# Reading the score stacks one round later, own instruction orders for the first and last rounds, and six DMA writes moved from ScalarE's queue to SyncE's

## The chip, the cores and the metric

The kernel runs on one NeuronCore of a Trainium2 chip. The metric is device time in microseconds (us) for one execution; the core has five engines that each run their own instruction stream in order: TensorE (PE), VectorE (DVE), ScalarE (ACT), GpSimd (POOL) and SyncE (SP, which here only issues DMAs). They meet through semaphores.

## The reference, cut to what matters

Input x is 32 batches of 256 x 128 floats. Four stages follow each other, each with a residual:

```
x = x + attention_a(layernorm(x))      # 16 heads of 8, no mask, head-wise centred correlations
x = x + ffn(layernorm(x))              # rms norm, latent attention with rope and causal mask, then
                                       # a mixture of 4 experts, one expert chosen per row
x = x + attention_b(layernorm(x), W)   # one head, band of 64 each side, repr + relu(...)
x = x + ffn(layernorm(x))              # the same ffn, same weights
```

`attention_a` is `softmax(xc . xc^T) . x` per head, where xc is x less its mean over the rows; the ffn's attention is `softmax(q . k^T / sqrt(8))` with a causal mask. The experts are `W2 . relu(W1 . x + b1) + b2` with 512 hidden units.

## The kernel before, in words

Work is cut into 64 items: items 0 to 31 are the batches in layer 1 (attention_a, then ffn), items 32 to 63 the same batches in layer 2 (attention_b, then ffn). A software pipeline runs over rounds: in round r an engine runs, for each stage, the steps of item r - LAG[stage]. `index` turns a step's name and a round into an item or an expert tile, and `steps` walks a hand-written list of names for each engine: ORDER_A while attention_a items are in the pipeline (I call these the full rounds), ORDER_B afterwards (band rounds). The names in the lists are the steps:

- pre (lag 0): `f_mom`, `f_rstd`, `f_norm` normalise; `xc`, `xc_cp`, `f_h`, `f_r`, `f_m`, `f_l` centre x and split it into three bf16 parts; `hs`, `sh` make the bound that is subtracted; `fw` writes the parts to DRAM in 4 DMAs; `fr` reads them back in 4 DMAs as a stack of six products per head (`f_stack`); `fs` puts the bound's row in with 2 DMAs. `f_nat` and `f_val` (POOL) make the values.
- first (lag 1): `f0` to `f7` are the score matmuls of attention_a, each followed by one exp on ACT; `fpv0/1`, `wtf`, `fot`, `fdiv` weight and normalise; `xmid` (POOL) adds the residual. In band rounds: `bs`, `bmax`, `bexp`, `bpt`, `bra`.
- pro (lag 2): the ffn's norm, `q`, `k`, `v`, and `qk_s`, `qk_h`, `qk_r`, `qk_m`, `qk_l`, the split of q and k; `qkw` writes them to DRAM in 6 DMAs on ACT's queue (the causal terms), `qkr` reads them back in 4 DMAs on SP into `c_stack`, a ring of 3.
- core (lag 4): `cq0` to `cq5` score matmuls whose maxima DVE takes; `mt`, `mc`, `md` transpose the maxima and put them into `c_stack` with 2 DMAs; `ck0` to `ck5` score again with the maxima in, exp on ACT, `csel` (POOL) cuts the causal triangle; `cpv0`.
- post (lag 5): `cpv1`, `cot1`, `at`, `y`, `xm`, `xt`, `lg`, `route`; sort (lag 6): `rank`, `pos`, `scat`, `park`.
- tiles: four items form a group, whose rows are scattered by expert and then run as 11 tiles of 128 rows, up to three a round (slots 0, 1, 2), 176 tiles in all. `tl` (SP) loads a tile's rows and its 578 KB of expert weights after two loads of addresses from the tables `tile_row` and `weight_row`, `tt`, `tx`, `tu`, `tr`, `td`, `ty` are its transpose, up and down projections, `ts` (SP) loads the address again and stores the result. `gl`, `gy`, `keep` collect a finished item.

PE, like every engine, waits in order: a step whose input is late holds all that stand behind it. `banks` gives score matmuls two PSUM tiles (`pair`) and all others four (`side`), in the order of PE's list. On SP the same holds for DMAs: a wait in `fw`, `fr`, `qkr`, `md`, `ts` or `tl` holds all DMAs behind it. The DMA issues of `write` are L377, of `read` L389, of `shift_rows` (`fs`, `md`) L396; `tl` is L441 to L444, `ts` L453 and L454; `mm` is L956 and the transposes are L967 and L1154.

## Time and profile before

| what | us |
|---|---|
| median of 3 runs | 2353.51 (2349.48 to 2363.51) |
| the profiled execution | 2345.58 |
| its span, first to last instruction | 2343.9 |
| PE busy | 1875.4 (80%) |
| DVE, ACT, POOL busy | 1593.8, 1197.5, 1142.7 |

The step `y` of item n stands in round n + 5 and its addition (L858) once in each, so the starts of that instruction mark the rounds. Item 0's is at 167.8 us, item 6's at 374.3 (tiles begin in its round), item 27's at 1144.7 (the end of the full rounds), item 28's at 1171.0, item 60's at 2094.4 and item 63's at 2204.2. So the fill lasts 167.8 us, six full rounds without tiles 34.4 us each, 21 full rounds with tiles 36.7 us each, the band rounds from 1171.0 to 2094.4 us 28.9 us each, and the drain after the last `y` 139.8 us, in which only the last tiles run.

### The profile page before, as it was taken

The numbers are of one execution on the slowest core, as the hardware profiler recorded it, in microseconds if no ns is written. First come the engines' busy times: TensorE is split into PE (matmuls) and PEld (weight loads), VectorE is DVE, ScalarE is ACT, GpSimd is POOL, SyncE is SP. The second block draws the span as 40 slices with busy tenths as digits, with TensorE's granted clock in tenths as the row PEclk, the third lists the DMA queues.
The fourth block names the chain that finished last, engine by engine and source line by source line (L and its number), as shares of the span: only waits on it lengthen the run. The fifth ranks groups of instructions, "written<-read, shape, count | busy, mean of one in ns | idle before, by whom it ended". The sixth has DMA issues, their size and how long they took to land.

```text
span 2343.9 us, 56206 instructions
## 1 busy us (share of the span) xinstructions
PE 1875.4 (80%) x19328; PEld 1272.3 (54%) x19360; DVE 1593.8 (68%) x4837; ACT 1197.5 (51%) x2385; POOL 1142.7 (49%) x1296
## 2 busy tenths in 40 slices
PE   2587779888888888888888888888888888887653
PEld 1244446555555555555566666666565666565542
DVE  2367777767767677777787877777877777775300
ACT  1455456565655656566555555555555545453321
POOL 2233443444545455455455655555555555554412
PEclk9788888999999999999999999999999999998766
DMA  4224445455555455555545554555554544554343
GB/s 132 96 70 140 147 151 184 145 183 158 160 156 153 144 157 150 169 154 148 150 145 152 149 147 144 149 151 146 148 153 143 155 141 137 145 156 147 106 125 100
DMA packets 320056, 339.05 MB, mean 145 GB/s; under 512 B 29584, under 2 KB 269472, under 8 KB 319776
## 3 DMA queue, kind: packets, MB, share of 16 engines
q1 hardware_dynamic: 192800, 268.32, 37.0%
q10 hardware_dynamic: 104448, 50.36, 7.3%
q0 software_dynamic: 22528, 16.79, 4.1%
q8 instruction: 158, 2.59, 0.5%
q14 instruction: 122, 1.00, 0.1%
HBM read 218.65 MB, written 115.87 MB: 143 GB/s over the span
## 4 chain that ended last, share of the span: by engine, by line
PE 48%; DMA 15%; DVE 12%; SPq 11%; ACT 6%; issue 5%; POOL 2%; ACTq 1%; POOLq 0%; DVEq 0%
PE side L956 27%; PE pair L956 14%; DVE maxima L851 6%; DMA f_stack<-shift_f 5%; PE side L967 5%; DMA c_stack<-max_t 4%; SPq L389 3%; ACT probs_c L684 3%; DMA w_tile<-in_experts 3%; DVE xm L870 2%; SPq L377 2%; SPq L396 2%; DMA terms_c<-qk_part_l 2%; ACT probs_f L609 1%; ACTq L377 1%
## 5 line engine op out<-in xcount | busy, mean ns | idle before, releaser
L851 DVE TENSOR_REDUCE maxima<-pair 128x4 f32<-128x1024 f32 (+1 forms) x384 | 463.1, 1218 | 156.6 <-PE pair L956 155.4
L684 ACT ACTIVATE probs_c<-pair 128x1024 f32<-128x1024 f32 x384 | 385.1, 1030 | 148.9 <-PE pair L956 147.6
L556 POOL TENSOR_SCALAR_AFFINE_SELECT probs_c<-probs_c 128x512 f32<-128x512 f32 (+1 forms) x384 | 302.0, 797 | 180.2 <-ACT probs_c L684 180.0
L609 ACT ACTIVATE probs_f<-pair 128x1024 f32<-128x1024 f32 x256 | 254.3, 1021 | 251.9 <-PE pair L956 250.0
L956 PE MATMUL pair<-c_stack 48*128 48x256 bf16 (+3 forms) x4096 | 322.5, 252 | 59.6 <-DMA c_stack<-max_t 48.2
L711 ACT ACTIVATE hidden<-side,w_tile 128x128 f32<-128x128 f32 x704 | 200.6, 370 | 179.2 <-PE side L956 179.2
L587 POOL DMA_INDIRECT whole<-y_by_expert,place x128 | 205.5, 1605 | 113.5 <-DMA y_by_expert<-y_tile 48.8
L956 PEld LDWEIGHTS pair<-c_stack 48*128 48x128 bf16 (+1 forms) x4096 | 164.3, 97 | 168.2 <-DMA c_stack<-max_t 63.8
L956 PE MATMUL side<-probs_c,values_c 128*32 128x256 f32 (+1 forms) x4096 | 212.6, 352 | 30.0 <-POOL probs_c L556 30.0
L956 PE MATMUL pair<-qmask_b,halves_b 64*128 64x256 bf16 (+1 forms) x1536 | 184.4, 320 | 50.3 <-ACT probs_c L684 19.0
L956 PE MATMUL side<-x_tile_t,w_tile 128*128 128x128 f32 x1408 | 217.4, 303 | 8.9 <-ACT x_tile_t L705 8.9
L956 PE MATMUL side<-w_tile,hidden 128*128 128x128 f32 x1408 | 217.5, 303 | 5.9 <-ACT hidden L711 5.8
L956 PEld LDWEIGHTS side<-x_tile_t,w_tile 128*128 128x128 f32 x1408 | 192.7, 212 | 30.9 <-issue 20.5
L934 DVE TENSOR_TENSOR y_tile<-side,w_tile 128x128 f32<-128x128 f32 x176 | 50.8, 289 | 232.7 <-PE side L956 226.0
L956 PEld LDWEIGHTS side<-w_tile,hidden 128*128 128x128 f32 x1408 | 191.5, 211 | 22.4 <-issue 12.4
L577 POOL DMA_INDIRECT rows_by_expert<-xm,place x128 | 131.2, 1025 | 139.6 <-DVE place L903 112.3
L956 PEld LDWEIGHTS side<-probs_c,values_c 128*32 128x32 f32 x4096 | 122.2, 116 | 109.7 <-POOL probs_c L556 37.1
L705 ACT ACTIVATE x_tile_t<-side,col 128x128 f32<-128x128 f32 x176 | 66.1, 375 | 221.5 <-PE side L1154 167.8
L501 POOL TENSOR_TENSOR l_rstd<-l_ve,minus_half 128x2 f32<-128x2 f32 x64 | 44.5, 696 | 272.7 <-DVE l_ve L829 272.7
L956 PE MATMUL pair<-f_stack 49*128 49x256 bf16 x1024 | 98.4, 298 | 87.7 <-DMA f_stack<-shift_f 86.3
L568 POOL TENSOR_TENSOR acc<-x_mid,y 128x256 f32<-128x256 f32 x64 | 53.1, 829 | 166.6 <-DVE y L858 166.6
L956 PE MATMUL side<-probs_f,values_f 128*32 128x256 f32 x2048 | 130.5, 397 | 3.4 <-ACT probs_f L609 3.4
(162 smaller groups left out, 3496.6 us busy)
## 6 DMA issues: line engine op xcount, KB each, us to landing
w_tile<-in_experts SPq DMA_DIRECT2D x176, 578.0 KB
c_stack<-terms_c SPq DMA_DIRECT2D x256, 192.0 KB
f_stack<-terms_f SPq DMA_DIRECT2D x128, 192.0 KB
terms_c<-qk_part_h ACTq DMA_DIRECT2D x128, 192.0 KB
terms_c<-qk_part_m ACTq DMA_DIRECT2D x128, 128.0 KB
x_tile<-rows_by_expert SPq DMA_DIRECT2D x176, 64.0 KB
y_by_expert<-y_tile SPq DMA_DIRECT2D x176, 64.0 KB, 1.8
terms_c<-qk_part_l ACTq DMA_DIRECT2D x128, 64.0 KB
```

What stands on the lines that cost most here:

```text
L377: engine.dma_start(terms[first:first + (times - 1) * step + 1:step, :, :].rearrange("s p t -> p s t"), part(x).unsqueeze(1).to_broadcast([ ...
L389: sp.dma_start(dst[i * HALF:i * HALF + DEEP, which, :, :].rearrange("r j t -> r (j t)"), terms[first[which]:first[which] + TERMS, i * HALF ...
L556: nc.gpsimd.affine_select(block_, block_, [[0, V if part < 2 else 2 * V], [1, P]], ALU.is_ge, zero, base=0, channel_multiplier=-1).then_in ...
L577: nc.gpsimd.indirect_dma_start(rows_d[g % 3], bass.IndirectOffsetOnAxis(ap=place[:, n, c:c + 1], axis=0), xm[:, n % 2, c, :], None).then_i ...
L587: nc.gpsimd.indirect_dma_start(whole[:, n % 2, c, :], None, y_d[g % 3], bass.IndirectOffsetOnAxis(ap=place[:, n, c:c + 1], axis=0), comput ...
L609: nc.scalar.activation(probs_f[:, slot, :, 2 * j:2 * j + 2, :].rearrange("p c i q -> p i c q"), pair(name, n)[:].rearrange("p i (c q) -> p ...
L684: nc.scalar.activation(dst.rearrange("p (j i) q -> p i j q", i=2), pair(name, n)[:].rearrange("p i (j q) -> p i j q", q=w), ACT.Exp).then_ ...
L705: nc.scalar.activation(x_tile_t[:, n % 2, :], side("tt" + name[2], n)[:, 0:P], ACT.Copy, scale=col[:, 1:2]).then_inc(tile_x, 1)
L711: last = nc.scalar.activation(hidden[:, n % 2, j, :], side("tu" + name[2], n)[:, j * P:(j + 1) * P], ACT.Relu, bias=w_tile[:, n % 3, 2 * H ...
L851: nc.vector.reduce_max(maxima[:, c, :].rearrange("p (i j) -> p i j", i=2)[:, :, j:j + nj], ps[:].rearrange("p i (j k) -> p i j k", j=nj), ...
L956: return nc.tensor.matmul(o, lhs_t, rhs, start=start, stop=stop, skip_group_check=over)
L967: last = nc.tensor.transpose(dst[0:rows, c * P:(c + 1) * P], src(c), ident)
```

## The change

Two new stages come in. `fw`, `fr`, `fs` and `f_val` move to stage `stack` (lag 1) and everything from `first` on is one round later (first 2, pro 3, core 5, post 6, sort 7), so there is a whole round between the split of an attention_a item and its scores. `qkr` moves to stage `cstack` (lag 4): it now stands a round after `qkw` and a round before the core. `c_stack` has a ring of 2 instead of 3, `x_in` 4 buffers instead of 3, `z_f`, `xz`, `x_ct`, `x_sq` three instead of two, `z_n` two instead of one, and the terms in DRAM two buffers. `qkw` is issued by SP. `ts` keeps the address that `tl` loaded in a register, instead of loading it again. The 13 loads of weights and constants are issued by ACT at its start instead of by SP. The orders of all engines are new, and there are four sets of them: for rounds below 5, full, band, and from round 64 on.

```
-LAG = {"load": -1, "pre": 0, "first": 1, "pro": 2, "core": 4, "post": 5, "sort": 6, "tile": None, "fetch": None}
+LAG = {"load": -1, "pre": 0, "stack": 1, "first": 2, "pro": 3, "cstack": 4, "core": 5, "post": 6, "sort": 7, "tile": None, "fetch": None}
...
+        ("stack", "fw fr fs f_val"),
+        ("cstack", "qkr"),
...
 ORDER_A = {
...
-    "sp": "xload ts0 tl0 gl md ts1 keep park fw tl1 fr fs ts2 qkr tl2",
+    "sp": "gl fw xload fr ts0 tl0 park md ts1 fs tl1 qkr ts2 keep tl2 qkw",
 }
 ORDER_B = {
...
-    "sp": "gl xload md keep ts0 park tl0 ts1 tl1 ts2 tl2 qkr",
+    "sp": "gl xload park keep md qkr ts0 tl0 ts1 tl1 qkw ts2 tl2",
 }
...
+def phase(r):
+    if r < LAG["core"]:
+        return 0
+    if r - LAG["first"] < B:
+        return 1
+    return 2 if r < N else 3
...
                 elif name == "fw":
                     sp.wait_ge(f_low, n + 1)
-                    if n:
-                        sp.wait_ge(f_stacked[(n - 1) % 2], F_READS * ((n - 1) // 2 + 1))
-                    write(sp, terms_f, F_SLOTS, lambda x: f_parts[x][:], f_written)
+                    if n >= 2:
+                        sp.wait_ge(f_stacked[n % 2], F_READS * (n // 2))
+                    write(sp, terms_f[n % 2], F_SLOTS, lambda x: f_parts[x][:], f_written)
...
+                elif name == "qkw":
+                    sp.wait_ge(qk_low, n + 1)
+                    if n >= 2:
+                        sp.wait_ge(qk_stacked[n % RING], C_READS * (n // RING))
+                    write(sp, terms_c[n % 2][C_FIRST[0]:, :, :], Q_SLOTS, lambda x: qk_parts[x][:, 0, :], qk_written)
+                    write(sp, terms_c[n % 2][C_FIRST[1]:, :, :], K_SLOTS, lambda x: qk_parts[x][:, 1, :], qk_written)
...
-                    row = sp.value_load(tile_row[0:1, g % 3, j:j + 1], min_val=0, max_val=ROWS - P)
+                    row = tile_at.pop(n)
                     sp.dma_start(y_d[g % 3][bass.ds(row, P), :], y_tile[:, n % 3, :]).then_inc(stored[n % 3], 16)
```

Three places show what the tables move. SP's queue in a full round with three tiles, before: the reads `qkr` (L389) stand directly ahead of the third tile's addresses and weights, and nothing of the causal writes is on this queue.

```order
L396 DMA f_stack<-shift_f 1x8x256 x2
L453 TENSOR_LOAD tile_row
L453 ISA x2
L454 ISA
L454 DMA y_by_expert<-y_tile 128x128
L389 DMA c_stack<-terms_c 48x1x2048 x4
L441 TENSOR_LOAD tile_row
L441 ISA x2
L442 TENSOR_LOAD weight_row
L442 ISA x2
L443 ISA
L443 DMA x_tile<-rows_by_expert 128x128
```

The same place in the changed kernel (L421 is `read`, L492 the store of `ts`, L501 `keep`; the weights of the third tile and the six writes follow):

```order
L421 DMA c_stack<-terms_c 48x1x2048 x4
L492 DMA y_by_expert<-y_tile 128x128
L501 DMA layer_out<-whole 128x2x128
L479 TENSOR_LOAD tile_row
L479 ISA x2
L480 TENSOR_LOAD weight_row
L480 ISA x2
L481 ISA
L481 DMA x_tile<-rows_by_expert 128x128
L482 ISA
L482 DMA w_tile<-in_experts 128x1156
```

The reads there are of writes issued a round earlier; the address load of `ts` is gone, and two DMAs come between the reads and the third tile's load.

SP's queue in a band round, before: the reads of `c_stack`, then `gl` and `xload`, then `md`, the two rows of maxima.

```order
L389 DMA c_stack<-terms_c 48x1x2048 x4
L459 DMA whole<-acc_parked 128x256
L406 DMA x_in<-layer_out 128x2x128
L396 DMA c_stack<-max_t 1x8x256 x2
L463 DMA out_x<-whole 128x2x128
```

And changed:

```order
L497 DMA whole<-acc_parked 128x256
L438 DMA x_in<-layer_out 128x2x128
L470 DMA acc_parked<-acc 128x256
L501 DMA out_x<-whole 128x2x128
L428 DMA c_stack<-max_t 1x8x256 x2
L421 DMA c_stack<-terms_c 48x1x2048 x4
```

The rows of maxima now go ahead of the reads instead of behind them.

PE at the start of a full round, before: the first two score steps of attention_a (`f_stack`, x8) stand behind the weighting of `cpv1`, and the third tile's transpose (L1154) comes some twenty rows later.

```order
L956 MATMUL pair<-qmask_b,halves_b 128x2x128 x4
L956 MATMUL pair<-c_stack 128x256 x4
L1154 MATMUL side<-c_sb,x_tile 128x128 x2
L956 MATMUL side<-probs_c,values_c 32x256 x8
L956 MATMUL side<-probs_c,values_c 32x128 x8
L956 MATMUL pair<-f_stack 128x256 x8
```

And changed:

```order
L986 MATMUL pair<-qmask_b,halves_b 128x2x128 x4
L986 MATMUL pair<-c_stack 128x256 x4
L1184 MATMUL side<-c_sb,x_tile 128x128
L986 MATMUL pair<-f_stack 128x256 x4
L986 MATMUL side<-x_tile_t,w_tile 128x128 x4
L1184 MATMUL side<-c_sb,x_tile 128x128 x2
L986 MATMUL pair<-f_stack 128x256 x4
L986 MATMUL side<-probs_c,values_c 32x256 x8
```

The first score step is now the third step of the round, all three transposes of tiles are among the first six, and `cpv1` is the eighth step instead of the fourth.

## Rows read from the trace of the kernel before

**Rows 1.** The page: busy time of the engines, share of the span.

```profile
PE 1875.4 (80%) x19328; PEld 1272.3 (54%) x19360; DVE 1593.8 (68%) x4837; ACT 1197.5 (51%) x2385; POOL 1142.7 (49%) x1296
```

**Rows 2.** Busy time by stretch: a fill round, untiled, tiled, band, drain.

```profile
core 0: us, PE busy (x) PEld busy (x) DVE busy (x) ACT busy (x) POOL busy (x), PEclk, DMA share, GB/s
58.80:87.40 28.60, 14.47 (x128) 8.28 (x128) 10.70 (x41) 11.25 (x17) 7.03 (x8) 0.74 0.25 79
...
167.80:374.30 206.50, 168.75 (x1828) 97.38 (x1824) 155.91 (x454) 112.03 (x168) 90.72 (x114) 0.86 0.44 142
374.30:1144.70 770.40, 661.27 (x7247) 426.61 (x7245) 557.52 (x1653) 460.40 (x834) 374.61 (x435) 0.94 0.54 159
...
1171.00:2094.40 923.40, 788.17 (x8027) 568.95 (x8058) 721.52 (x2231) 475.58 (x1076) 534.04 (x588) 0.96 0.51 147
...
2204.20:2344.00 139.80, 62.20 (x322) 56.10 (x321) 11.06 (x50) 26.59 (x90) 36.97 (x27) 0.65 0.43 117
```

**Rows 3.** PE's waits, 31.5 to 147.5 us: us in total, times, longest.

```profile
PE pair L956 <- DMA f_stack<-shift_f: 44.6, 4, 12.6
```

**Rows 4.** PE's waits, 167.8 to 374.3 us, full rounds without tiles.

```profile
PE side L956 <- POOL probs_c L556: 10.3, 6, 1.8
...
PE pair L956 <- DMA c_stack<-max_t: 3.7, 4, 1.0
```

**Rows 5.** PE's waits, 374.3 to 1144.7 us, full rounds with tiles.

```profile
PE pair L956 <- DMA f_stack<-shift_f: 40.7, 20, 3.9
PE side L967 <- DVE wt_f L791: 21.7, 20, 1.2
...
PE side L1154 <- DMA w_tile<-in_experts: 10.3, 7, 2.3
PE pair L956 <- DMA c_stack<-max_t: 4.9, 2, 3.4
```

**Rows 6.** PE's waits, 1171.0 to 2094.4 us, band rounds.

```profile
PE pair L956 <- DVE maxima L851: 31.1, 61, 0.7
PE pair L956 <- DMA c_stack<-max_t: 30.9, 18, 3.5
PE pair L956 <- ACT probs_c L684: 22.8, 88, 0.5
```

**Rows 7.** PE's waits, 2204.2 to 2344 us, the drain.

```profile
PE side L1154 <- DMA w_tile<-in_experts: 37.0, 12, 5.8
```

**Rows 8.** The chain of waits in a tiled full round: start us, us, what.

```profile
828.80 5.55 DMA terms_c<-qk_part_l
834.37 0.82 SPq L389
...
839.85 6.48 DMA w_tile<-in_experts
```

**Rows 9.** The queue of SP: its waits, 374.3 to 1144.7 us.

```profile
SPq L389 <- DMA terms_c<-qk_part_l: 108.1, 21, 8.8
SPq L453 <- DVE y_tile L934: 73.3, 41, 5.9
SPq L396 <- ACT max_t L671: 65.8, 21, 6.5
```

**Rows 10.** Issue of causal writes on ACT's queue: ns min/median/max.

```profile
L377 ACTq DMA_DIRECT2D terms_c<-qk_part_h x128: 366/397/1967, 75.2 to 2143.0; - x128
L377 ACTq DMA_DIRECT2D terms_c<-qk_part_m x128: 432/512/1712, 75.7 to 2143.5; - x128
L377 ACTq DMA_DIRECT2D terms_c<-qk_part_l x128: 339/530/2077, 76.2 to 2144.0; - x128
```

**Rows 11.** SP's address load for the store of a tile.

```profile
L453 SPq TENSOR_LOAD <-tile_row x176: 262/276/1436, 363.8 to 2319.8; - x176
L453 SPq FUSED_REGOPS  x176: 152/158/180, 364.1 to 2320.1; - x176
```

**Rows 12.** The chain of waits, untiled full round: landing of the maxima.

```profile
231.00 1.78 DMA c_stack<-max_t
```

**Rows 13.** The chain of waits, band round: landing of the maxima.

```profile
1614.75 4.59 DMA c_stack<-max_t
```

**Rows 14.** The chain of waits, untiled full round: POOL's normalising between triangles.

```profile
204.74 1.22 POOL z_n L513
205.96 0.78 POOL z_n L513
```

More of the change, by code:

```diff
@@ L86 @@
 BAND_ONLY = set("f_xz bzt bt bs bmax bexp bpt bra".split())
-ORDER_A = {
[6 rows of a table removed]
-    "pool": "p_rstd f_rstd l_rstd gy scat qk_s acc y_rms csel0 csel1 csel2 f_nat csel3 csel4 f_xz xmid csel5 f_val",
-    "sp": "xload ts0 tl0 gl md ts1 keep park fw tl1 fr fs ts2 qkr tl2",
+ORDER_START = {
[6 rows of a table added]
+    "pool": "csel0 p_rstd f_rstd csel1 f_nat gy f_xz csel2 csel3 y_rms l_rstd acc csel4 scat qk_s csel5 f_val xmid",
+    "sp": "xload ts0 gl tl0 keep ts1 tl1 ts2 fw tl2 md fr fs qkr park qkw",
+}
+ORDER_A = {
[6 rows of a table added]
+    "pool": "p_rstd f_rstd l_rstd f_nat gy qk_s f_xz csel0 y_rms csel1 csel2 scat acc csel3 f_val xmid csel4 csel5",
+    "sp": "gl fw xload fr ts0 tl0 park md ts1 fs tl1 qkr ts2 keep tl2 qkw",
 }
 ORDER_B = {
[5 rows of a table removed]
-    "pool": "p_rstd f_rstd l_rstd gy acc scat y_rms csel0 qk_s csel1 csel2 f_xz xmid csel3 csel4 csel5",
-    "sp": "gl xload md keep ts0 park tl0 ts1 tl1 ts2 tl2 qkr",
-}
[5 rows of a table added]
+    "pool": "p_rstd gy l_rstd f_rstd qk_s f_xz y_rms csel0 acc csel1 csel2 xmid scat csel3 csel4 csel5",
+    "sp": "gl xload park keep md qkr ts0 tl0 ts1 tl1 qkw ts2 tl2",
+}
+ORDER_END = {
[5 rows of a table added]
+    "pool": "f_xz p_rstd l_rstd gy y_rms qk_s csel0 csel1 acc csel2 csel3 xmid scat csel4 csel5 f_rstd",
+    "sp": "md qkr ts0 xload tl0 ts1 tl1 ts2 gl tl2 park keep qkw",
+}
+ORDERS = (ORDER_START, ORDER_A, ORDER_B, ORDER_END)
+def phase(r):
[4 more added lines that the diff above has]
+    return 2 if r < N else 3
 TABLE_ROUND = {last + LAG["sort"]: g for g, last in enumerate(LAST_OF)}
@@ L145, in steps @@
 def steps(engine, r):
-    order = ORDER_A if r - LAG["first"] < B else ORDER_B
-    for name in order[engine].split():
+    for name in ORDERS[phase(r)][engine].split():
         n = index(name, r)
@@ L283, in build @@
         x_mid_d = nc.dram_tensor("layer_1_out", (B, T, D), F32).ap()
-        terms_f, terms_c = (nc.dram_tensor(f"terms_{x}", (n, P, T), BF16).ap() for x, n in (("f", TERMS + 1), ("c", 2 * TERMS)))
+        terms_f, terms_c = ([nc.dram_tensor(f"terms_{x}_{i}", (n, P, T), BF16).ap() for i in range(2)]
+                            for x, n in (("f", TERMS + 1), ("c", 2 * TERMS)))
         rows_d = [nc.dram_tensor(f"rows_by_expert_{i}", (ROWS, D), F32).ap() for i in range(3)]
@@ L415, in step @@
                         sp.wait_ge(scores_f, 2 * G * (n - 1))
-                    read(f_stack[:, n % 2, :, :, :], terms_f, F_FIRST, f_stacked[n % 2])
+                    read(f_stack[:, n % 2, :, :, :], terms_f[n % 2], F_FIRST, f_stacked[n % 2])
                 elif name == "fs":
@@ L425, in step @@
                         sp.wait_ge(scores_k, 6 * (n - RING + 1))
-                    read(c_stack[:, n % RING, :, :, :], terms_c, C_FIRST, qk_stacked[n % RING])
+                    read(c_stack[:, n % RING, :, :, :], terms_c[n % 2], C_FIRST, qk_stacked[n % RING])
                 elif name == "md":
@@ L468, in _ @@
                 shift_rows(dst, minus_b[:], minus_loaded)
-            first = True
+            tile_at = {}
             for r in ROUNDS:
@@ L472, in _ @@
                     step(name, n)
-                if first:
-                    first = False
-                    for dst, src in LOADS:
-                        sp.dma_start(dst, src).then_inc(weights_loaded, 16)
                 if r in CLEAR_AT:
@@ L1011, in step @@
                                 rhs = probs_c0[:, half, h, :] if kc == 0 else probs_c1[:, half, h, :]
-                                last = mm(ps[v * QUAD:(v + 1) * QUAD, kc * P:T], tile(values_c[:, n % RING, :], kc, 2 * half + p, v), rhs,
+                                last = mm(ps[v * QUAD:(v + 1) * QUAD, kc * P:T], tile(values_c[:, n % V_RING, :], kc, 2 * half + p, v), rhs,
                                           start=p + kc == 0, stop=p + kc == 2)
```

105 lines of the change are left out of this document (51 added, 54 removed), and 33 rows, old and new, of tables (ORDER_A, ORDER_B, ORDER_END, ORDER_START).

## The prediction

> **What bounds the kernel now.** I read the busy times first, then the same by stretch, then what PE waited for in each stretch, then the chain of waits and SP's own queue. PE is the fullest engine, 1875.4 us or 80% of the span [rows 1]. By stretch [rows 2] it is busy 28.1 us of each 34.4 us round in the six full rounds without tiles, 31.5 of 36.7 us in the 21 with tiles, and 788 of 923 us in the band rounds; DVE is behind it everywhere (26.5 us of the 36.7). So a round is PE's work plus the holes in PE's row, and only those holes can be won by moving DMAs and reordering: 37.8 us without tiles, 109.1 us with tiles, 135.2 us in the band rounds. The fill is another thing: PE has 14.5 us of work in a fill round of 28.6 us. In the drain it has 62 us of work in 139.8 us.
>
> The holes have names. In the fill PE waits 44.6 us in four waits for the last row of `f_stack` [rows 3]; in tiled full rounds 40.7 us for the same, 1.9 us a round, its largest single wait [rows 5]; in band rounds 30.9 us for the maxima's rows of `c_stack` and 53.9 us for DVE or ACT to free one of the two score tiles [rows 6]; in the drain 37.0 us for tile weights [rows 7]. The chain of waits of a tiled round shows one mechanism behind some of this [rows 8]: the causal writes land 5.55 us after their last issue, SP stands in front of `qkr` for that long, issues the four reads, then the third tile's addresses, and the weights land 6.48 us later, when PE is already there. SP stands at that place for 108.1 us in the 21 rounds, 5.1 us each [rows 9].
>
> **The change, part by part.** Sums are made against the profiled execution, 2345.6 us, which is 7.9 us under the median of the runs shown.
>
> *Attention_a's stack a round earlier than its use.* Before, split, four writes, four reads, two rows and their landing all lay between the split and the next round's first score step. Now a round lies in between. In the fill the four waits of 44.6 us are all of this kind; the longest, 12.6 us, is the first item, for which nothing else can run, and stays. That removes 32.0 us. The bound on the other side: if another 8 us of chain, of the 14.5 us of work in such a round, comes out one after another instead, 24 us. I take **-32**, since PE and ACT are each under half busy there. In tiled full rounds it removes **-40.7**. The writes and the reads are not fewer, they lie beside PE's work.
>
> *One more round.* The pipeline has one stage more ahead of the scores. The added round holds one item's split only, and it runs while the first stack is being written and read. Between 0 and the 14.5 us of a whole fill round; nearer nothing, as only the preparation is in it: **+4**.
>
> *Maxima ahead of the reads.* In a band round the two rows of maxima were issued behind the four reads and took 4.59 us to land [rows 13]; where nothing stood ahead of them they took 1.78 [rows 12]. PE's wait for them is at most 3.5 us, so the 2.8 us between the two landings is most of it. The reads now follow. Waits for these rows sum to 3.7 + 4.9 + 30.9 = 39.5 us in the three stretches [rows 4 to 6]. What may stay: `md` still comes behind a tile's weights of the round before. Between 0 and 39.5; I take **-30**.
>
> *The six writes on SP.* They cost 2 x (0.40 + 0.51 + 0.53) = 2.9 us a round by their medians [rows 10], now on SP and no longer on ACT. ACT is busy 21.9 us of 36.7, so leaving it is worth nothing. SP waits 108.1 + 73.3 + 65.8 = 247.2 us of 770.4 [rows 9], so it works 24.9 us in a tiled round; it gains 2.9 and loses the address loads of `ts`, 0.28 + 0.16 us by 2.75 tiles, 1.2 us [rows 11]: 26.6 us, under PE's 31.5. The wait of 5.1 us in front of `qkr` goes, since its writes are a round old; what is late next on SP is `fr`, which waits for `fw` with only `xload` in between. The cover is the 3.1 us a round that SP stands at `md` and the 3.5 us at stores: the writes cost nothing as long as that 6.6 us holds.
>
> *The third tile's weights.* Its transpose moves from the middle of PE's round to the sixth step, its down projection stays late (40th of 53 steps of the list). From one to the other are 19 of 53 steps, about 12 us of a 34 us round. In between come the store, `keep`, the addresses and the landing: 5.5 us from the first read of `qkr` to the issue of the weights, less its four reads (3.1 us) when SP is through with them in time, about 1 us for store and `keep`, and 6.5 us for the landing [rows 8]: 9.9 us, or 13 if the reads come in between. The bounds are 0 and 1 us over 21 rounds, as against 10.3 us of such waits now [rows 5]. I take half a microsecond a round on top: **+11**.
>
> *POOL's order.* Before, the normalising of z_n, 2.0 us, stood between the causal triangles [rows 14], and PE waited 10.3 us in six untiled rounds for the triangles [rows 4]. It is now early in the list; `xmid` still stands ahead of the last two triangles, but `cpv1` is four steps later on PE. Between 0 and -10: **-6**.
>
> *Drain.* The address load of `ts` stood between the end of a tile and the next load; 11 tiles by 0.44 us [rows 11] is **-5**; the bounds are 0 and -10. *Everything else of the new orders* (which score steps stand side by side, the waits for DVE and ACT of rows 6 and for wt_f of rows 5, 75.6 us in all): I see swaps in both directions and take 0, with bounds of half of it either way, 38 us. The loads of constants on ACT, the buffers and the ring of 2: nothing, as the waits on them are a round old.
>
> Sum: -32 - 40.7 + 4 - 30 + 11 - 6 - 5 = -98.7, so 2345.6 - 98.7 = **2247 us**.
>
> One rule speaks against moving the writes. The row shows that on ACT's queue they land 5.55 us after issue while SP's traffic runs [rows 8]. The Trainium skill (DMA: Bandwidth & Descriptors, "Queues, rings and completion order") says that SP and ACT each own a row of rings on the same 16 DMA engines, and that an engine takes turns between rows with work, a packet at a time. By that rule the writes gave up a turn of their own and now stand behind a tile's weights, and `fw` stands behind them. No row here shows both ways; the second rival is its price.
>
> **Rivals.**
>
> *The holes come back elsewhere.* PE's list is in order, so a step that is no longer late can let PE run into the next late one: wt_f (21.7 us now, [rows 5]), the third tile, DVE's maxima. For it: the waits of rows 6 are many and short, a sign of a tight order. Against: the f_stack wait is one long hole in the round, and DVE has 10 us of slack in it. If three quarters of the 40.7, half of the 30 and a third of the 32 return, the time is 2247 + 30 + 15 + 11 = **2303 us**. Chance 0.18.
>
> *SP becomes the bound, slower than before.* In a full round SP issues `qkw`, `gl`, `fw` and then stands in `fr` until `fw` has landed. If `fw` lands behind the causal writes, that is some 6.5 us instead of a moment, on top of 26.6 us of work, and `ts0`, `tl0` and all behind them are later, the third tile's weights above all, which PE meets at its sixth step. Up to the 6.6 us of cover nothing happens; past it each microsecond counts in 21 rounds. It takes 4.7 us a round to eat up the 98.7. With 6.5 us a round, 137 us: 2247 + 137 = **2384 us**. For it: full rounds have the most DMA, 0.54 of the engines' time [rows 2]. Against: the 5.1 us in front of `qkr` goes at the same time. Chance 0.09.
>
> *The clock pays too.* The granted clock is 0.74 in a fill round, 0.86 without tiles, 0.94 with, 0.96 in band rounds [rows 2], lowest where PE waits most. If it came to 1.0 in full rounds, 661.3 x 0.06 + 168.8 x 0.14 = 63 us of PE's busy time would go: 2247 - 63 = **2184 us**. The Trainium skill (TensorE: Matmul & The Clock Gate, "What's actually happening") says that the throttled state is the default and activity lifts it, which would make fewer holes worth more than their length. Against: many of the small holes stay. Chance 0.11.
>
> *My forecast*, 2247, has 0.62, with its own range 2195 to 2295.
>
> **How the numbers follow.** The range takes in the clock's case below and, above, the first rival with the 38 us of unknown order less a little: 2178 to 2332. Left out are mainly the second rival and the tails. About 1% is what a measurement of this kernel tells from no change, so 2330 to 2377 is no change. Faster: the forecast, the clock and half of the first rival's spread, 0.81; the rest of that rival is no change, 0.10; slower 0.09.
>
> **What would show it right or wrong.** Right: PE's wait for f_stack is gone but for the first; rounds without tiles near 32 us, with tiles near 35, and fill rounds near 20; the landing of the maxima in band rounds near 1.8 us, band rounds near 28; SP's wait at L389 of some 5 us a round gone; the drain near 135 us. The last `y` should come about 94 us earlier. Wrong: PE waiting for w_tile by more than 1 us a round (the third tile), SP waiting for terms_f by more than 5 us a round (the second rival), or the waits for wt_f, maxima and probs_c grown by what f_stack lost (the first).

## The result, and the profile after

The changed kernel takes 2194.49 us (median of 4, 2187.25 to 2197.07) against 2358.51 us for the kernel before: a ratio of 0.9294, 95% interval 0.9237 to 0.935. The forecast was 2247 us with a range of 2178 to 2332. The direction and the range held. Between the two profiled executions the gain was 152 us, 1.5 times the 98.7 us that I had summed, and 2194.49 lies just under the 2195 to 2295 that I gave to my own mechanism.

By the starts of `y` (now one round later for each item) the gain falls on these stretches. One slip in what stands above has to be set right first: the `y` at 2094.4 us is item 59's, not item 60's, so the band stretch holds 31 rounds of 29.8 us before, not 32 of 28.9. The sums by stretch are not touched by it, but one sign is: with -24 us over 31 rounds my own sum asked for 29.0 us a band round, not for 28.

| stretch | before, us | after, us | change | forecast |
|---|---|---|---|---|
| 0 to y of item 0 (fill) | 167.8 | 141.1 | -26.7 | -28 |
| items 0 to 6, full without tiles | 206.5 | 210.7 | +4.2 | -9 |
| items 6 to 27, full with tiles | 770.4 | 741.4 | -29.0 | -33 |
| items 27 to 28 | 26.3 | 29.8 | +3.5 | |
| items 28 to 59, band | 923.4 | 861.8 | -61.6 | -24 |
| items 59 to 63, last rounds | 109.8 | 90.0 | -19.8 | 0 |
| drain | 139.7 | 116.9 | -22.8 | -5 |

(The forecast's 30 us for the maxima's landing is spread over the stretches by the waits of [rows 4 to 6].) Against the profiled span the sum is -152 us; the forecast was -99. Kernels whose lists are the same in a stretch do not repeat to the tenth: the untiled rounds took 210.6 us here and 205.8 in the run that differs only after round 64, the drain 116.9 and 112.9 in the run that differs only before round 5. So the +4.2 us is not told from nothing, but the -9 did not come.

The page of the changed kernel, busy time of the engines, answers to [rows 1]:

```profile
PE 1867.1 (85%) x19328; PEld 1256.4 (57%) x19360; DVE 1581.5 (72%) x4837; ACT 1204.1 (55%) x2385; POOL 1140.0 (52%) x1296
```

PE does the same work with less waiting around it. The same stretches as in [rows 2], in the changed kernel:

```profile
core 0: us, PE busy (x) PEld busy (x) DVE busy (x) ACT busy (x) POOL busy (x), PEclk, DMA share, GB/s
...
141.10:351.80 210.70, 173.04 (x1836) 98.04 (x1835) 144.04 (x454) 115.26 (x172) 89.13 (x112) 0.88 0.47 152
351.80:1093.20 741.40, 664.29 (x7249) 427.95 (x7245) 527.81 (x1652) 463.85 (x834) 380.31 (x433) 0.94 0.55 161
...
1123.00:1984.80 861.80, 770.48 (x8003) 552.82 (x8034) 745.78 (x2220) 473.56 (x1070) 521.89 (x586) 0.99 0.56 157
...
2074.80:2191.70 116.90, 65.36 (x324) 56.55 (x322) 11.18 (x53) 26.78 (x90) 36.84 (x27) 0.66 0.52 141
```

The holes (stretch less PE busy) went from 109.1 to 77.1 us in tiled full rounds and from 135.2 to 91.3 us in band rounds. In band rounds the granted clock also rose from 0.96 to 0.99 and PE's busy time fell by 17.7 us for the same instructions; in full rounds PE's busy time did not fall (661.3 and 664.3 us with tiles, 168.8 and 173.0 without).

What PE waits for in tiled full rounds now, to be read against [rows 5]:

```profile
PE pair L986 <- DMA c_stack<-terms_c: 21.5, 16, 2.1
PE side L997 <- DVE wt_f L821: 21.4, 21, 1.3
PE side L997 <- DVE xm L900: 12.6, 20, 0.8
```

The 40.7 us for `f_stack`, the 10.3 us for tile weights and 15.3 us for POOL's triangles, on which I had put no price in these rounds, are gone; a wait that was not there before has come, for the causal reads, at the first step of the round, and the one for `xm` grew from 3.3 to 12.6 us. In band rounds, against [rows 6]:

```profile
PE pair L986 <- DVE maxima L881: 28.6, 65, 2.2
PE pair L986 <- DMA c_stack<-max_t: 20.7, 30, 2.0
PE side L997 <- DVE xm L900: 16.9, 27, 0.7
```

The wait for ACT to free a score tile, 22.8 us, has left the list. In full rounds without tiles, against [rows 4], one wait went, one grew and one is new:

```profile
PE pair L986 <- DMA c_stack<-max_t: 10.3, 5, 4.7
PE pair L986 <- DVE maxima L881: 10.1, 15, 0.9
...
PE side L986 <- POOL probs_c L590: 1.1, 5, 0.2
```

The triangles' wait fell from 10.3 to 1.1 us, the one for the maxima's rows rose from 3.7 and the one for DVE to free a score tile (`maxima`) is new; the holes are 37.7 us as before. The rows land later there: in the rounds where the chain of waits passes through them, 1.77 and 1.78 us before, 1.77 to 6.07 (median 4.56 of five) now. In the new list of these rounds `fr`, with four reads of 192 KB, stands ahead of `md`; in the old one it stood behind. The rows took 6.07, 3.84 and 4.56 us where the last of these reads was issued 0.5 to 2.1 us before them, and 1.77 us where it was 9.5 us before; the remaining one, 5.16 us, came behind a tile's weights as well.

And in the drain, against [rows 7], 37.0 us of waits for weights have become 10.6:

```profile
PE side L1184 <- DMA w_tile<-in_experts: 10.6, 8, 4.6
```

### The profile page after: what moved, and what is told of

Same layout as the page of the kernel before. It is cut to its first block, busy times and chain, and to the rows that moved or that the text cites. A ratio compares the mean times of both kernels' runs of the same rounds, so it can differ in the third digit from the quotient of the medians.

```text
span 2191.7 us, 55498 instructions
## 1 busy us (share of the span) xinstructions
PE 1867.1 (85%) x19328; PEld 1256.4 (57%) x19360; DVE 1581.5 (72%) x4837; ACT 1204.1 (55%) x2385; POOL 1140.0 (52%) x1296
## 3 DMA queue, kind: packets, MB, share of 16 engines
q1 hardware_dynamic: 295536, 316.71, 48.2%
## 4 chain that ended last, share of the span: by engine, by line
PE 44%; DVE 22%; DMA 14%; SPq 10%; issue 6%; ACT 3%; POOL 2%; POOLq 0%; DVEq 0%; ACTq 0%
PE side L986 27%; PE pair L986 12%; DMA c_stack<-terms_c 7%; DVE maxima L881 7%; PE side L997 4%; SPq L428 3%; SPq L421 3%; DMA w_tile<-in_experts 3%; DMA c_stack<-max_t 2%; DVE xm L900 1%; DVE z_f L768 1%; ACT probs_f L645 1%; PE side L1184 1%; DVE y_sq L892 1%; SPq L479 1%
## 5 line engine op out<-in xcount | busy, mean ns | idle before, releaser
L590 POOL TENSOR_SCALAR_AFFINE_SELECT probs_c<-probs_c 128x512 f32<-128x512 f32 (+1 forms) x384 | 310.8, 820 | 142.1 <-ACT probs_c L720 134.6
L986 PE MATMUL pair<-c_stack 48*128 48x256 bf16 (+3 forms) x4096 | 302.5, 248 | 48.1 <-DMA c_stack<-max_t 37.9
L645 ACT ACTIVATE probs_f<-pair 128x1024 f32<-128x1024 f32 x256 | 259.1, 1025 | 77.5 <-PE pair L986 76.9
L621 POOL DMA_INDIRECT whole<-y_by_expert,place x128 | 205.6, 1607 | 109.8 <-DMA whole<-acc_parked 71.3
L986 PE MATMUL side<-x_tile_t,w_tile 128*128 128x128 f32 x1408 | 223.1, 307 | 14.2 <-ACT x_tile_t L735 9.2
L986 PE MATMUL pair<-qmask_b,halves_b 64*128 64x256 bf16 (+1 forms) x1536 | 180.7, 314 | 57.2 <-DMA c_stack<-terms_c 30.5
L584 POOL TENSOR_TENSOR qk<-rope_a,rope_b 128x512 f32<-128x512 f32 x64 | 81.4, 1272 | 283.5 <-issue 143.1
L986 PE MATMUL side<-w_tile,hidden 128*128 128x128 f32 x1408 | 210.0, 296 | 6.1 <-ACT hidden L741 6.1
L986 PEld LDWEIGHTS side<-w_tile,hidden 128*128 128x128 f32 x1408 | 181.6, 202 | 23.3 <-issue 12.2
L986 PEld LDWEIGHTS side<-probs_c,values_c 128*32 128x32 f32 x4096 | 123.4, 117 | 83.6 <-issue 35.4
L986 PE MATMUL pair<-f_stack 49*128 49x256 bf16 x1024 | 106.9, 298 | 28.1 <-DVE maxima L881 14.2
```

Source lines behind the costliest of these rows:

```text
L584: nc.gpsimd.tensor_tensor(qk[:], rope_a[:], rope_b[:], ALU.add).then_inc(qk_sum, 1)
L590: nc.gpsimd.affine_select(block_, block_, [[0, V if part < 2 else 2 * V], [1, P]], ALU.is_ge, zero, base=0, channel_multiplier=-1).then_in ...
L621: nc.gpsimd.indirect_dma_start(whole[:, n % 2, c, :], None, y_d[g % 3], bass.IndirectOffsetOnAxis(ap=place[:, n, c:c + 1], axis=0), comput ...
L645: nc.scalar.activation(probs_f[:, slot, :, 2 * j:2 * j + 2, :].rearrange("p c i q -> p i c q"), pair(name, n)[:].rearrange("p i (c q) -> p ...
L986: return nc.tensor.matmul(o, lhs_t, rhs, start=start, stop=stop, skip_group_check=over)
```

## The experiments

Each time below is a median; ratios are to the kernel before as it ran beside the experiment (medians of 2370.26 to 2374.42 us), with their 95% intervals. Round lengths come from the starts of `y` in the experiment's own trace.

**The six writes back on ACT.**

```
 ORDER_A
-    "act": "tx0 f0 ... bt sh ck4 ck5",
+    "act": "tx0 f0 ... bt sh ck4 ck5 qkw",
-    "sp": "gl fw ... ts2 keep tl2 qkw",
+    "sp": "gl fw ... ts2 keep tl2",
```

The same in the other three sets: `qkw` leaves SP's list and is last in ACT's.

> The changed kernel with the six causal writes back on ACT's queue, last in each of ACT's lists; all else as changed. Theory 1 (the writes are hidden on either engine; the gain is the stages and the orders): 2185 to 2210 us. Theory 2 (two rows of rings are better than one: with the writes on SP's rings, fw lands behind them, SP waits 43 us for terms_f and PE 21.5 us for the causal reads in tiled full rounds): those waits shrink by half or more and the time is 2160 to 2180 us. Theory 3 (ACT is held at its list's end by the wait for qk_part_l, as it was before, and the next round's first exps are late): 2215 to 2260 us, with PE waiting for ACT probs_f or x_tile_t at the start of a round.

Measured: 2347.05 us, 0.9912 (0.987 to 0.9953). All but an eighth of the gain is gone. No theory's range held; theory 3 is the nearest, with PE waiting for `x_tile_t` as it said: band rounds 31.4 us instead of 27.8, tiled full rounds 37.8 instead of 35.3. The chain of waits of a band round in this kernel, start us, us, what:

```profile
1524.91 0.65 ACT probs_c L704
...
1525.60 0.37 ACTq L399
...
1526.20 0.31 ACTq L399
...
1526.53 0.53 ACTq L399
...
1527.09 0.49 ACTq L399
...
1527.61 0.62 ACTq L399
...
1528.26 0.51 ACTq L399
...
1528.87 0.38 ACT x_tile_t L725
```

Theory 3's cause is not there: the chain has no long wait for `qk_part_l`. The six issues themselves, 3.2 us from 1525.60 to 1528.77, stand between the last work of one round and `tx0` of the next on a stream that runs in order, and PE waits for `tx0`:

```profile
PE side L976 <- ACT x_tile_t L725: 130.9, 65, 5.3
```

In the changed kernel that wait is 9.2 us. The 3.6 us that a band round grew are two things: 1.6 us are longer holes (141.9 us in 31 rounds against 91.3), and 2.0 us are PE's own busy time, at a granted clock of 0.93 instead of 0.99. Theory 2, the turn of their own, is refuted for this kernel: in tiled full rounds PE's wait for the causal reads is 17.9 us here against 21.5 us with the writes on SP, and SP's wait for `fw` to land 45.6 us against 43.1. In full rounds without tiles the writes were better on ACT: 33.2 us a round, against 34.3 to 35.4 in the kernels of this document that have the new lists and the writes on SP.

**The writes on ACT, a round later and at a better place.**

```
-        ("cstack", "qkr"),
+        ("cstack", "qkw qkr"),
...
 ORDER_B
-    "act": "tx0 tr0 zt tx1 bexp ..."
+    "act": "tx0 tr0 qkw zt tx1 bexp ..."
```

In the other three sets it stands behind `tr0` too.

> The changed kernel with the six causal writes on ACT, but a round later, behind tx0 and tr0 of the next round instead of ahead of them (qkw in the stage of qkr). Writes on ACT at the end of its list cost 3.6 us a band round and 2.5 us a tiled full round, with their 3.3 us of issue between bt and tx0 in the chain. Theory 1 (the place costs: the issue time stands ahead of a tile step that PE meets early): most of it comes back, 2200 to 2250 us, PE's wait for x_tile_t from 131 us to under 50. Theory 2 (any 3 us on ACT's stream cost as much, since ACT's steps are tight everywhere): 2300 to 2350 us.

Measured: 2277.98 us, 0.959 (0.954 to 0.9641). Half comes back, and the time lies between the two theories. In band rounds the place was the cost: 28.3 us a round, nearly the 27.8 of the changed kernel. In tiled full rounds, where ACT is busy 22 us a round against 15, it is 38.7 us. The issues now stand between `tr0` and `f1`, and PE waits for an exp of attention_a (`f1`, by its place in the list):

```profile
PE pair L976 <- ACT probs_f L629: 43.4, 41, 3.6
```

**The writes on SP alone, in the kernel before.**

```
 ORDER_B
-    "act": "tx0 bexp ... ck5 bt qkw",
+    "act": "tx0 bexp ... ck5 bt",
-    "sp": "gl xload ... ts2 tl2 qkr",
+    "sp": "gl xload ... ts2 tl2 qkw qkr",
```

In ORDER_A, too, it stands directly ahead of `qkr`.

> The kernel before with one part of the change alone: the six writes issued by SP, directly ahead of qkr, ACT's list without them, all else old. Theory 1 (the writes at ACT's end were on the path at every round's start in the old kernel too): 1.5 to 3 us less a band round, 2290 to 2330 us. Theory 2 (the old kernel's round start was held by the tile loads and the stack, so ACT's 3 us were hidden, as I priced it): within 1% of before. Theory 3 (SP's queue in front of the third tile gets 3 us longer): slower, up to 2400 us, with w_tile waits up.

Measured: 2399.1 us, 1.0108 (1.0059 to 1.0157): about 1% slower, and so within theory 3's range. Its sign shows, but small: PE's wait for tile weights in tiled rounds rose from 10.3 to 17.3 us, and these rounds took 36.9 us instead of 36.7. Most of the loss is in band rounds, by a mechanism that none of the theories had. Writes and reads of about 1.5 MB now go onto one queue ahead of `md`, with only `gl` and `xload` in between, and the maxima's two small rows land after them. The chain of a band round:

```profile
1520.63 0.69 SPq L391
...
1521.38 6.68 DMA c_stack<-max_t
...
1528.11 0.61 PE pair L951 x4
```

A landing of 6.68 us, against 4.59 us in [rows 13] and 1.78 us in [rows 12]. These are single rounds; over all band rounds in which the chain of waits passes through this landing the median is 5.2 us of 23, against 4.0 us of 20 in the kernel before. PE's wait for it in band rounds doubles from 30.9 to 60.0 us and a band round takes 31.2 us. So moving the writes does not pay by itself. What it needs besides, later reads, the new lists or both, no run separates.

**One part alone: the causal reads a round later, in the kernel before.**

```
-LAG = {... "pro": 2, "core": 4, ...}
+LAG = {... "pro": 2, "cstack": 3, "core": 4, ...}
+        ("cstack", "qkr"),
-    "sp": "xload ts0 tl0 gl md ts1 keep park fw tl1 fr fs ts2 qkr tl2",
+    "sp": "xload ts0 tl0 gl md qkr ts1 keep park fw tl1 fr fs ts2 tl2",
-    "sp": "gl xload md keep ts0 park tl0 ts1 tl1 ts2 tl2 qkr",
+    "sp": "gl xload md qkr keep ts0 park tl0 ts1 tl1 ts2 tl2",
```

> The kernel before with one part of the change: qkr a round later, right behind md in SP's lists; writes on ACT, a ring of 3, all other orders old. My sum gave -30 us for the maxima's landing; SP's wait of 5.1 us a round at L389 goes too, with which the third tile's weights come earlier. Theory 1 (maxima's landing): 2315 to 2335 us against 2353 to 2358, PE's wait for c_stack<-max_t from 48 us to under 15, band rounds 29 us, full rounds hardly changed. Theory 2 (the reads now collide with the tile loads that follow them and the core's first step waits for the reads): within 1% of the kernel before.

Measured: 2464.61 us, 1.0402 (1.0366 to 1.0438). As a whole much slower, and yet the band rounds show the step I had priced: 28.8 us a round instead of 29.8, so 32 us in 31 rounds, with PE's wait for the maxima down from 30.9 us to

```profile
PE pair L957 <- DMA c_stack<-max_t: 4.3, 6, 1.4
```

The holes fell by 25.8 us, about what this wait lost, and PE's busy time by 5.9 us, at a clock of 0.98 instead of 0.96.

The loss is in the full rounds, 42.2 us with tiles instead of 36.7. There the four reads now stand ahead of `fw`, `fr` and `fs` of the same round, and the next round's scores need those:

```profile
PE pair L957 <- DMA f_stack<-shift_f: 125.7, 21, 7.6
PE side L1155 <- DMA w_tile<-in_experts: 28.4, 18, 3.2
```

Three microseconds more in front of a chain with no slack in it cost 4.0 us a round (125.7 less 40.7, over 21), and 5.0 in the rounds without tiles, where the same wait rose from 0.4 to 30.5 us. With tiles it is not the reads alone: SP also stands 298.2 us for `y_tile` (73.3 before), in a list that has `ts1` ahead of `fw`. This speaks for bringing in the two stages together; a kernel with the stack's stage alone was not run.

**Stages and SP's lists new, the four other engines' orders old.**

The sets for the first and the full rounds have the lists of PE, DVE, ACT and POOL from the old ORDER_A, those for the band and last rounds from the old ORDER_B, both without `qkw`; SP's lists are the new ones. For PE in full rounds:

```
-    "pe": "cq0 tt0 f0 tu0 tt1 tt2 f1 cpv1 cq1 td0 zt ...",
+    "pe": "cq0 tt0 tt1 cpv1 f0 f1 tu0 cq1 zt cq2 xc ...",
```

> The changed kernel (stages, buffers, SP's new lists, writes on SP, one address load a tile) with the old full and band orders on PE, DVE, ACT and POOL, in the first and last rounds too. Theory 1 (the stages carry most: stack waits gone whatever the order): 2250 to 2290 us, PE's wait for f_stack under 10 us. Theory 2 (the orders carry most, since they were made for the new stages): 2310 to 2360 us, with new waits in place of f_stack. Band rounds: 29 to 30 us each by theory 2, 28.3 or less by theory 1.

Measured: 2396.51 us, 1.0115 (1.008 to 1.0151). About 1% slower than the kernel before, above the range of either theory; theory 2's mechanism holds. The fill keeps 17.0 of its 26.7 us (item 0's `y` at 150.8 us) and PE no longer waits for `f_stack`, but a tiled full round takes 39.7 us (in an execution 16 us above the kernel's median). Of the 63 us that the 21 rounds grew, 36 are PE's busy time, at a clock of 0.89 instead of 0.94, and 27 are holes. The chain shows where the hole went: the last two causal writes and the last of `fw`, the landing, and ACT.

```profile
710.25 0.59 SPq L399
...
710.89 0.54 SPq L399
...
713.03 0.48 SPq L399
...
713.55 3.83 DMA terms_f<-f_part_m
...
717.46 0.10 ACT f_part_h L644
```

ACT's stream in the same moment, start us, us, what, and in brackets how long ACT stood:

```profile
717.46 0.41 ACT L644 CAST f_part_h<-x_ct 128x256 bf16<-128x256 f32 x1 [4.19 <-DMA terms_f<-f_part_m]
```

`f_h` of the next item overwrites the part that `fw` still reads, and stands in the middle of ACT's exps. `sh`, which overwrites the row that `fs` still sends, holds ACT as well. Over the 21 tiled rounds:

```profile
ACT shift_f L660 <- DMA f_stack<-shift_f: 55.5, 19, 4.3
ACT f_part_h L644 <- DMA terms_f<-f_part_m: 47.0, 12, 9.2
```

In the changed kernel the first is absent and the second is 1.5 us, once. `fw` lands 3.83 us after its last issue; before, its median landing was 1.9 us. This is close to my second rival, a landing of `fw` that holds an in-order stream, with the stream being ACT's and not SP's. That the causal writes ahead of it on the queue make it late is not shown: with these writes on ACT's queue, in the first experiment, the medians of `fw`'s four writes are 2.8 to 3.3 us, against 2.4 to 3.3 in the changed kernel. In all three the third tile's weights are issued shortly ahead of `fw`; in the old list `md`, `ts1`, `keep` and `park` stood between `fw` and the tile ahead of it.

**The old orders in band rounds alone.**

```
 ORDER_B
-    "pe": "cq0 tt0 cq1 tu0 cq2 bs cpv1 zt tt1 ...",
+    "pe": "cq0 cq1 cq2 tt0 bs cpv1 zt cq3 lat ...",
```

Likewise DVE, ACT (without `qkw`) and POOL; SP's list is the new one.

> The changed kernel with the old orders of PE, DVE, ACT and POOL in the band rounds alone (first, full and last rounds as changed; SP's list new everywhere). Band rounds are 27.8 us now and were 29.8. If the band gain is the maxima ahead of the reads (SP's list): 27.8 to 28.3 us a round and 2195 to 2215 us in all. If it is the order of the four engines (shorter waits for DVE and ACT): 29 to 29.8 us a round, 2230 to 2260 us.

Measured: 2266.32 us, 0.9576 (0.9546 to 0.9606). A band round takes 30.3 us against 27.8, 78 us in 31 rounds, in an execution 15 us above the kernel's median; by the ratios the order of the four engines in band rounds is worth 66 us. That is about what the whole band stretch gained. In the traces 32 us of it are holes and 46 PE's busy time, at a clock of 0.94 instead of 0.99. SP's new list with the old orders is no better than all old (29.8 us), though `md` stands ahead of the reads. SP's own waits say why:

```profile
SPq L499 <- DMA whole<-y_by_expert,place: 284.1, 30, 15.4
SPq L407 <- DVE qk_part_l L814: 84.1, 30, 4.0
SPq L426 <- ACT max_t L705: 15.5, 2, 8.0
```

`keep` stands ahead of `md` in the new list and waits for a gather that the old order of POOL starts late; `md` stands behind it. The last line shows that it matters: SP waits for the maxima in only 2 of the 31 rounds, so in the others they were ready before it came to `md`. PE waits 37.8 us for their rows, though these land in 2.2 us (median of 29). With the new orders SP still waits 135.0 us at `keep` in band rounds, but then 144.9 us for the maxima as well, so that `keep` holds nothing up, and it does not wait for `qk_part_l` at all.

**The last rounds with the band orders, the first rounds with the full orders.**

```
-ORDERS = (ORDER_START, ORDER_A, ORDER_B, ORDER_END)
+ORDERS = (ORDER_START, ORDER_A, ORDER_B, ORDER_B)
```

And in a kernel of its own:

```
-ORDERS = (ORDER_START, ORDER_A, ORDER_B, ORDER_END)
+ORDERS = (ORDER_A, ORDER_A, ORDER_B, ORDER_END)
```

> The changed kernel with the band orders in rounds 64 and on instead of the orders of their own. After item 59's y the changed kernel takes 206.9 us against 249.6 us of the kernel before. Theory 1 (their own orders bring it): 15 to 35 us slower than the changed kernel, ratio to before 0.935 to 0.945, PE's wait for w_tile in the drain above 25 us. Theory 2 (what brings it is SP without address loads and without ACT's writes): within 5 us of the changed kernel.

Measured: 2185.54 us, 0.9224 (0.9183 to 0.9266).

> The changed kernel with the full orders in rounds below 5 too. Item 0's y is at 141.1 us against 167.8 before. Theory 1 (the stage that parts the split from the scores brings it, and the order is worth little): y of item 0 at 141 to 147 us, total within 6 us of the changed kernel. Theory 2 (the order of the first rounds brings it): y of item 0 at 155 us or later, 12 us or more slower.

Measured: 2191.61 us, 0.925 (0.9213 to 0.9288). Neither is distinguishable from the changed kernel (0.9237 to 0.935). The last rounds take 92.2 and the drain 117.2 us without orders of their own, against 90.0 and 116.9 us; item 0's `y` stands at 141.1 us with the full orders as in the changed kernel. So two of the four order sets bring nothing that can be measured. The fill's gain does not need an order of its own; with the old full lists the same stages brought 17.0 us of it, with the new ones 26.7. The reason that the first of the two expectations gives in its theory 2 fails in part: ACT's writes are not in the end's gain, for with the writes on ACT the last rounds and the drain took 89.2 and 116.9 us.

**The address of a tile loaded again at its store.**

```
-                    row = tile_at.pop(n)
+                    row = sp.value_load(tile_row[0:1, g % 3, j:j + 1], min_val=0, max_val=ROWS - P)
```

> The changed kernel with the store of a tile loading its address again, as before. I priced this load at 5 us, in the drain alone; the drain (after the last y) went from 139.8 to 116.9 us, with the same length whether the last rounds have orders of their own or not. Theory 1 (the load is a large part of the drain's gain, since the next tiles' loads are queued behind it): drain 125 to 135 us, 10 to 20 us slower in all, up to 30 if full rounds suffer. Theory 2 (5 us as priced): within 8 us of the changed kernel.

Measured: 2214.94 us, 0.9356 (0.9308 to 0.9404); the interval meets that of the changed kernel, so the traces have to carry it. Drain 124.1 instead of 116.9 us (112.9 to 117.2 in the other runs with the new lists and one address load), and tiled full rounds 36.4 instead of 35.3 us, where PE's wait for the causal reads grows:

```profile
PE pair L986 <- DMA c_stack<-terms_c: 38.6, 20, 3.9
```

Two address loads now stand ahead of `qkr`, of 0.93 us each (0.76 and 0.17 by the medians of these rounds; [rows 11] has 0.28 and 0.16 over the whole run of the kernel before, but there too it was 0.64 and 0.17 in tiled full rounds), and the reads' wait grew by 0.8 us a round; band rounds, where SP has room, do not change (27.6 us).

**Two attempts at better.** First the causal reads ahead of the second tile, then `f_norm` out of the way of `xm` on DVE:

```
 ORDER_A
-    "sp": "gl fw xload fr ts0 tl0 park md ts1 fs tl1 qkr ts2 keep tl2 qkw",
+    "sp": "gl fw xload fr ts0 tl0 park md qkr ts1 fs tl1 ts2 keep tl2 qkw",
```

> The changed kernel with qkr ahead of ts1, fs and tl1 in SP's list of full rounds. PE waits 21.5 us in 21 tiled full rounds for these reads and about nothing for tile weights. Theory 1 (those waits go, the tiles have slack): 10 to 20 us faster than the changed kernel, tiled rounds 34.5 us. Theory 2 (the hole moves to the tile or to fs): within 6 us, with w_tile or f_stack waits up.

Measured: 2163.96 us, 0.9109 (0.9058 to 0.916), clear of the changed kernel. Theory 1 held, with more than it asked: tiled full rounds 33.9 us instead of 35.3. In the changed kernel the chain of a tiled round runs through SP, reads at its end:

```profile
627.62 0.66 SPq L428
...
632.56 0.34 SPq L482
633.00 0.81 SPq L421
...
635.36 8.45 DMA c_stack<-terms_c
```

Landing took 8.45 us (7.6 to 9.1 in 16 of the 21 rounds), with a tile's 578 KB directly ahead of the reads and another behind. With the reads moved, the wait for them drops out of PE's list of these rounds; what leads it is `wt_f` with 18.1 us.

```
 ORDER_B
-    "dve": "... rq rk f_norm y1 pos ty0 qk_r xm ty1 ..."
+    "dve": "... rq rk y1 pos ty0 qk_r xm f_norm ty1 ..."
-    "pool": "... qk_s f_xz y_rms csel0 acc ..."
+    "pool": "... qk_s y_rms csel0 f_xz acc ..."
```

> The changed kernel with f_norm behind xm on DVE in band rounds (and f_xz behind y_rms and csel0 on POOL, which needs f_norm). The chain of band rounds goes through f_norm's 1.48 us into y, y_sq and xm, and PE waits for xm 16.9 us in 31 rounds. Theory 1 (DVE's order ahead of xm sets the end of the round): 10 to 35 us faster, band rounds 26.7 to 27.5 us. Theory 2 (PE's work and the other waits fill it): within 6 us.

Measured: 2178.25 us, 0.9204 (0.9156 to 0.9253): not clear of the changed kernel. The band rounds took 27.25 us against 27.57 to 27.80 in the runs that have the changed kernel's lists there, 10 to 17 us in all, and PE's 16.9 us of waiting for `xm` fell out of the list, so the lower end of theory 1 is likely, but not shown.

The two list edits together, and the first and last rounds without orders of their own:

```
-ORDERS = (ORDER_START, ORDER_A, ORDER_B, ORDER_END)
+ORDERS = (ORDER_A, ORDER_A, ORDER_B, ORDER_B)
```

> The reads moved (as in e8), f_norm moved (as in e11), and no orders of their own for the first and the last rounds, together. If all add up: 2130 to 2165 us; if they are all nothing: 2180 to 2200 us.

Measured: 2152.75 us, 0.9092 (0.9044 to 0.914). The best of all that ran, 9% under the kernel before; what it adds to the moved reads alone (0.9109) is within the error.

## Why the prediction was right, and where it was not

**The stack of attention_a, -32 and -40.7: right in size, but not by the stages alone.** PE waits 6.0 us once instead of 44.6 us for the stack in the same stretch (31.5 us on), 38.6 us less where I had 32, and the fill became 26.7 us shorter; so 12 us of the fill went elsewhere, where I had put 4 for the extra round. In tiled rounds the sum of the steps was -33 and -29.0 was measured. That nearness is partly luck: the 15.3 us of waits for POOL's triangles went without having been priced, and 21.5 us for the causal reads and 9.3 us more for `xm` came. And the same stages with the old orders made these rounds 3.0 us longer. I treated the wait as a hole that closes when its cause goes. It closes only if the lists put nothing else in its way; there `f_h` and `sh` were in the way.

**The six writes: the step that failed.** I wrote that "ACT is busy 21.9 us of 36.7, so leaving it is worth nothing". A busy share says nothing of six issues at the head of the next round's chain. With the writes back on ACT the kernel loses 6.2 points of ratio, about 146 us; with them at a better place on ACT, 3.0 points. These are prices in the new orders, whose `tu0` is PE's fourth step; in the old lists the move alone loses 1.1%. Both signs were outside what I allowed for this step. In the prices a lower clock is included, 2.0 of the 3.6 us of a band round. The rule on rows of rings, which I set against the change, did not show: the waits for the reads and for `fw` are the same within 4 us with the writes on either queue. What showed is that two small rows land later the more stands ahead of them (`md` in band rounds: 2.2, 4.0 and 5.2 us by the medians). Whether it is the queue that they share or all the traffic of that moment, no run separates.

**The orders of DVE, ACT, PE and POOL: the term that was mis-sized.** I gave them 0 with 38 us either way. In band rounds alone they are worth some 66 us by the ratios, and of the drain's 22.8 us about 13.5 (130.4 us with old orders, 116.9 with new); the last four rounds gain 19.8 us with the new orders and nothing with the old (111.8 us). How much of this is the orders as such, and how much that they fit the new stages, stays open: the new orders were not run on the old stages. So most of what brought the total down hangs on terms that I had put at nothing, and that the range held is partly luck.

**Maxima ahead of the reads, -30: mechanism right.** The part alone gave 32 us in the band rounds of the kernel before. In the changed kernel the wait fell by only 10 us over the run (48.2 to 37.9). In band rounds the landing fell from a median of 4.0 us to 2.2 (four rounds: 1.99 to 3.19) and the wait from 30.9 to 20.7 us; why the wait did not follow the landing is not shown. In full rounds without tiles both grew, since `fr`'s reads now stand ahead of `md`. My price took the three stretches alike.

**The third tile, +11: right in kind, wrong in name.** (Its transpose moves from the 24th to the 6th of 54 steps, 18 steps and not 19; its down projection is the 42nd.) SP does reach the end of its list late in tiled full rounds. Not the tile's weights but `qkr` was what PE met too early, 21.5 us of waits; moving it ahead of a tile gained 1.4 us a round. **Drain, -5:** the address load was worth 7.2 us there and 1.1 us a tiled full round besides, which I had counted as nothing on SP. In the drain the count was wrong and not the price: 19 tiles are stored behind the last `y`, not 11, and 19 loads of 0.42 us (that run's medians in the drain) are 8.0 us. **POOL's order, -6:** the wait went, 10.3 us to 1.1, but no time with it: in the same rounds the waits for the maxima's rows and for DVE's `maxima` took its place, 6.6 and 10.1 us more.

**The rivals.** The first (holes come back) did not decide the result, but it is what the untiled rounds show, where the holes stayed at 37.7 us, and what the old orders show. The second has its mechanism on record in two kernels, none of them the changed one: 42.2 us rounds when reads stand ahead of `fw`, and ACT held by `fw`'s landing. In the changed kernel SP waits 43.1 us for `fw` in 21 rounds, 2.1 us each, under the 6.6 us of cover. The third, the clock, gave 17.7 us, in band rounds and not in full ones, where it stayed at 0.94 with tiles and rose from 0.86 to 0.88 without, with no less busy time. Its 2184 us is the figure nearest to the result, but not by its mechanism. The Trainium skill (TensorE: Matmul & The Clock Gate, "What's actually happening") says that activity lifts the clock; the band rounds agree across kernels: 0.99 at 27.8 us a round, 0.98 at 28.3 and 28.8, 0.96 at 29.8, 0.94 at 30.3, 0.93 at 31.2 and 31.4. The tiled rounds do too: 0.95 at 33.9, 0.94 at 35.3, 0.89 at 37.8 to 39.7, 0.88 at 42.2. So a hole costs more than its length, in both directions, and my sum priced every hole at its length.

Of the signs that I had set, the waits for `f_stack` and for the causal writes at SP are gone as I said, and the tiled rounds (35.3 us) and band rounds came out near. The untiled rounds (35.1 us instead of 32) did not, and the last `y` came 129 us earlier instead of 94.

## What to carry to other kernels

Price a DMA that is issued from a computing engine by its issue time at its place in that engine's stream, not by the engine's busy share: six issues of 0.5 us at the end of ACT's list cost 3.6 us a band round while ACT was half idle, more than half of it through the clock that fell with the longer holes. A wait that is removed is a gain only once every in-order list that passes the spot has been read for what is met next; two stages added without new orders lost 1%, with them the kernel gained 7%. Put small DMAs that something waits for ahead of large ones on their queue, and among the large ones first the one that the next round needs first.

## What the runs showed of the hardware that I had not expected

The issue of one multi-part DMA occupied its engine's sequencer for 0.4 to 0.6 us (medians of 0.45, 0.54 and 0.53 us for the three kinds of causal write), and ACT, issuing six of them in a row, started none of the activations queued behind them (2.67 us of ACT's time until `tx0` in the trace with the writes on ACT). The landing of two 4 KB rows was 1.78 us with no reads close ahead, 4.59 us behind four reads and 6.68 us behind six writes and four reads, in single rounds (in band rounds 2.2 to 5.9 us and 2.3 to 7.0 us behind the last two); four 192 KB reads between two tiles' weights took 8.45 us. PE's busy time for the 31 band rounds' same instructions ran from 770.5 us at clock 0.99 to 832.0 us at 0.93, the latter with the writes on ACT:

```profile
1163.90:2137.80 973.90, 831.95 (x8034) 583.73 (x8033) 747.70 (x2220) 473.32 (x1070) 521.64 (x585) 0.93 0.49 139
```

So of the 112 us between the band stretches of these two kernels 61 us are PE's own time, at the lower clock, and only the rest are longer holes.
